# Batch 0's output projection moved into the end of batch 1's attention, in a six-sublayer decoder kernel

## The chip, the cores and the metric

The kernel runs on one NeuronCore of a Trainium2 chip. The metric is device time of one execution in microseconds (us); below, PE is the matmul engine TensorE, DVE is VectorE, ACT is ScalarE, POOL is GpSimd and SP is SyncE, whose queue issues most of the transfers. Each engine runs its own instruction stream in order, and streams meet only at semaphores: an instruction waits until a counter has reached a value, and raises another counter when it ends.

## What is computed

Two decoder layers over x of shape (2, 512, 256), with a context of shape (2, 1024, 256). Each of the six sublayers adds its output to x and normalises the sum over the last axis:

```python
x = _layernorm(x + _L0_attn_ref(x, ...))            # attention among the 16 heads of one row
x = _layernorm(x + _L0_xattn_ref(x, ctx, ctx, mask, pad, Wq, Wk, Wv, Wo))   # 16 heads, 1024 keys
x = _layernorm(x + _L0_ffn_ref(x, w_gate, w_up, w_down))   # quantised gated MLP
x = _layernorm(x + _L1_attn_ref(x, ...))            # causal, 16 heads, 512 keys, projection W_proj
x = _layernorm(x + _L1_xattn_ref(ctx, x, wq, wk, wv))
x = _layernorm(x + _L1_ffn_ref(x, ...))             # routed to 8 experts
```

Two things matter here. Both attentions end with `out @ Wo.T` (or `W_proj`) on the whole 256-wide row, so a row's projection needs all 16 heads of that row, but nothing of another row or batch. And the MLP that follows the first of them begins with `scale = max(|x|) / 32767` over the whole of x, so nothing of it can be rounded before the last row is normalised.

## The kernel before

Rows are held as NT = 8 tiles of 128 (`X[:, i, :]`); tiles 0 to 3 (QT = 4) are batch 0 and tiles 4 to 7 are batch 1. There are four attention passes in `passes`: x0 and x1 (cross attention of layer 0, batch 0 and 1, "full", 1024 keys) and s0 and s1 (causal self attention of layer 1). `attend(p)` is written once per engine. A pass goes over 8 pairs of heads, 8 score tiles (j = 0 to 7) per pair, and is software-pipelined: PE computes scores (`score`), DVE adds the mask and takes the row's extreme (`row_max`), ACT takes the exponential (`exp`), PE transposes the probabilities (`turn`), ACT and DVE copy them out of PSUM (`out_pT`), PE multiplies by the values (`values`), ACT copies the result (`out_oT`), PE transposes it back (`back`), and DVE sums it into `osum` (`finish`). When a pass has all its heads, DVE's `normalise_heads` divides and writes `att`, and raises the counter `pass`. Pass x1 follows x0 without a break, so the heads of batch 0 are finished and normalised while batch 1 is still in its first pair; after the last pair of x1 the pipeline drains with nothing beside it.

After x1, PE transposes two of the MLP's weight matrices (`weights_transposed`, six groups of four 128x128 blocks, copied out by ACT's `wT_out`), waits for `pass` 2 and runs `project_all`: for each tile i, transpose `att` (ACT's `turned_att_pair` copies it to `attT`), multiply by the projection weights, and let DVE's `residual` add the result to X and take its moments (three linked instructions). `ln_step` does the normalisation in two halves: after tile 3 and tile 7 DVE writes the variances, POOL raises them to the power -1/2 (`rstd_half`), and `ln_rows` scales four tiles. `ln_transposes` on PE and `xT_out` on ACT turn X into `xT`. Two products of context and weights for layer 1's cross attention (`ahead_value(0, 0)` and `ahead_value(1, 1)`) stand between and after these transposes; the first argument is a running number that picks a PSUM bank and that ACT's `ahead_out` repeats. Then DVE finds the largest |x| (`amax`), PE spreads it over the partitions (`amax_spread(0)`), DVE rounds x, and PE begins the MLP's `gate_up`.

After s1 the same `project_all` stands with `wproj1`, without the weight transposes, then `ln_transposes(3, ...)` and `x_score(0)`.

`mm` is at L574 and ACT's `copy` at L1065, so most matmuls and copies carry those lines; they are told apart by their tiles.

Of the kernel before, what the change touches and what calls it, by code (L numbers as in the profile page):

```python
# [18 lines left out]
P = 128  # L19
# [29 lines left out]
def build(nc, t, out):  # L49
    ctx = ExitStack()  # L50
    with ctx:
# [289 lines left out]
        def turned_att_pair(act, copy, i, key):  # L341
            of_rows(act, "aT_ready", key, i + 1)
            wait(act, sg("y" + key), i - 1)
            copy(attT[:, i % 2, :, :], ps[4 + i % 2][:, 0:2 * P].rearrange("p (c n) -> p c n", c=KC))\
                .then_inc(sg("aT_copied"), 1)
# [226 lines left out]
        def _(pe):  # L572
# [61 lines left out]
            def project_all(w, key):  # L634

                def turn(i):
                    of_rows(pe, "aT_copied", key, i - 1)
                    for c in range(KC):
                        m = pe.transpose(ps[4 + i % 2][:, c * P:c * P + P], att[:, i, c * P:c * P + P], ident[:])
                    m.then_inc(sg("aT_ready"), 1)  # L640
                turn(0)
                for i in range(NT):
                    if i + 1 < NT:
                        turn(i + 1)
                    of_rows(pe, "aT_copied", key, i + 1)
                    wait(pe, sg("added" + key), i - 1)
                    for c in range(KC):
                        m = mm(ps[6 + i % 2][:, 0:D], attT[:, i % 2, c, :], w[:, c, :], c == 0, c == KC - 1)
                    m.then_inc(sg("y" + key), 1)
# [102 lines left out]
            def attend(p):  # L752
# [56 lines left out]
                halves = p["kb"] // 4  # L809
                if not p["prev"]:  # L810
# [3 lines left out]
                def body(i, last):  # L814
# [3 lines left out]
                    for j in range(8):  # L818
# [24 lines left out]
            weights_transposed(0, ((0, FC, KC), (1, FC, KC)))  # L843
            pe.wait_ge(sg("pass"), 2)
# [33 lines left out]
            def gate_up(n):  # L878
# [5 lines left out]
                if n == 2:  # L884
                    pe.wait_ge(sg("ahead_copied"), 2)
# [20 lines left out]
            for g in range(3):  # L906
                ahead_key(2 + g, 1, g)
# [1151 lines left out]
```

## Time and profile before

| | us |
|---|---|
| median of 3 runs | 913.82 (910.6 to 914.27) |
| the profiled execution | 914.28 |
| its span | 912.5 |
| PE busy | 780.8 (86%) |
| DVE busy | 679.8 (75%) |
| ACT busy | 477.6 (52%) |
| POOL busy | 257.4 (28%) |
| mean granted PE clock | 0.962 of full |

The profiled execution took 914.28 us by the clock of the runs and 912.5 us as a span of instructions; 1.8 us lie around the span. No engine is busy throughout, so the time is set by a chain that changes engines. The timeline of one engine lists instructions by start, with the length of each merged group and, in brackets, how long the engine had been idle before it and which instruction released it. The start of one group minus the start of the next is what the engine really spends; the printed length of a matmul includes a pipeline latency that overlaps the next.

### The profile page before, as it was taken

What the parts mean: (1) busy time and instruction counts of PE and PEld (TensorE: products, weight loads), DVE (VectorE), ACT (ScalarE), POOL (GpSimd) and SP (SyncE); (2) the same over time, 40 slices, a digit from 0 to 9 for tenths busy, and PEclk for the clock granted to TensorE, in tenths of its full rate; (3) what the DMA queues carried; (4) which work ended last, traced back from release to release, by engine and by line L of the source; (5) the groups of instructions that cost most, each with busy time, mean ns of one, the idle gap of its engine ahead of it and who ended that gap; (6) DMA issues with size and microseconds to landing.
All of it is one profiled execution on the core that took longest, in us unless ns stands there. A gap on an engine that the chain in (4) does not pass through costs nothing.

```text
span 912.5 us, 13799 instructions
## 1 busy us (share of the span) xinstructions
PE 780.8 (86%) x4418; PEld 503.0 (55%) x4418; DVE 679.8 (75%) x1303; ACT 477.6 (52%) x828; POOL 257.4 (28%) x241
## 2 busy tenths in 40 slices
PE   5687886679999998999997999898899997999880
PEld 2555664435555555555555545684555555567670
DVE  4999999669889889998885649855888886444225
ACT  0021112228878877788783465725788883322220
POOL 0615426443555570024200446410001000000304
PEclk9799999779999999999999999999999999999995
DMA  8301101531132132111104100037511110000323
GB/s 271 112 1 46 47 1 46 182 126 46 63 106 73 61 121 101 33 39 29 35 14 139 46 1 1 20 94 257 170 58 58 53 36 1 1 1 3 126 99 98
DMA packets 50899, 64.18 MB, mean 70 GB/s; under 512 B 4320, under 2 KB 42432, under 8 KB 50592
## 3 DMA queue, kind: packets, MB, share of 16 engines
q1 hardware_dynamic: 49792, 61.44, 20.7%
q0 software_dynamic: 768, 2.10, 0.7%
q8 instruction: 27, 0.44, 0.2%
q14 instruction: 24, 0.20, 0.1%
q10 hardware_dynamic: 288, 0.00, 0.0%
HBM read 40.46 MB, written 19.92 MB: 66 GB/s over the span
## 4 chain that ended last, share of the span: by engine, by line
PE 57%; DVE 21%; ACT 10%; issue 7%; POOL 2%; DMA 1%; ACTq 0%; SPq 0%; POOLq 0%; DVEq 0%
PE psum L574 38%; PE psum L783 15%; ACT R L1180 5%; DVE R L248 4%; DVE R L256 4%; DVE R L1451 3%; ACT R L1065 3%; PE psum L805 2%; DVE small L1607 1%; DVE R L1677 1%; POOL R L2008 1%; DVE X L1425 1%; DVE stats L1418 1%; DVE X L1413 1%; POOL slot_in L2003 1%
## 5 line engine op out<-in xcount | busy, mean ns | idle before, releaser
L1180 ACT ACTIVATE R<-R,negm 128x1024 f32<-128x1024 f32 (+4 forms) x256 | 213.3, 852 | 27.9 <-DVE negm L1523 15.4
L783 PE MATMUL psum<-ident_s,R 128*128 128x128 f32 x1344 | 191.7, 275 | 24.8 <-ACT R L1065 13.8
L783 PEld LDWEIGHTS psum<-ident_s,R 128*128 128x128 f32 x1344 | 154.9, 141 | 72.9 <-ACT R L1180 45.9
L1065 ACT ACTIVATE R<-psum 128x512 f32<-128x512 f32 (+3 forms) x273 | 140.7, 521 | 91.5 <-PE psum L574 45.5
L1536 DVE COPY R<-psum 128x512 f32<-128x512 f32 (+1 forms) x192 | 122.8, 640 | 3.2 <-PE psum L783 2.9
L574 PE MATMUL psum<-qks 96*128 96x512 bf16 (+3 forms) x384 | 115.1, 355 | 3.4 <-DVE R L1703 1.8
L574 PE MATMUL psum<-R,vst 128*32 128x512 f32 x768 | 102.1, 604 | 0.0
L1934 POOL COPY vst<-R 128x128 f32<-128x128 f32 (+2 forms) x64 | 18.1, 285 | 294.4 <-PE psum L574 231.9
L1526 DVE CUSTOM_DVE_ANT_0 R<-psum,R 128x1024 f32<-128x1024 f32 x64 | 77.9, 1219 | 20.3 <-issue 11.9
L574 PEld LDWEIGHTS psum<-qks 96*128 96x128 bf16 x384 | 32.3, 98 | 81.5 <-DVE negm L1526 51.7
L574 PE MATMUL psum<-R,ident_s 128*128 128x256 f32 x256 | 63.3, 410 | 16.0 <-DVEq L1414 8.8
L1523 DVE CUSTOM_DVE_ANT_0 R<-psum,causal_s 128x128 f32<-128x128 f32 (+3 forms) x128 | 59.5, 485 | 16.8 <-issue 15.6
L574 PEld LDWEIGHTS psum<-R,ident_s 128*128 128x128 f32 x256 | 52.5, 207 | 26.7 <-DVE R L256 11.0
L1837 POOL TENSOR_TENSOR rstd<-small 128x4 f32<-128x4 f32 x12 | 16.3, 1355 | 151.7 <-DVE small L1432 151.7
L1132 ACT ACTIVATE R<-R 128x256 f32<-128x256 f32 x8 | 3.3, 416 | 101.9 <-DVE R L1456 101.9
L1065 ACT ACTIVATE work<-psum 128x512 f32<-128x512 f32 x64 | 38.3, 598 | 34.6 <-PE psum L574 33.6
L574 PE MATMUL psum<-wqkv,xT_s 128*128 128x384 f32 (+1 forms) x96 | 36.6, 515 | 11.6 <-DMA R<-in_L_bout 9.2
L1526 DVE CUSTOM_DVE_ANT_0 R<-psum,cs 128x1024 f32<-128x1024 f32 x32 | 39.0, 1218 | 5.9 <-issue 5.8
L1526 DVE CUSTOM_DVE_ANT_0 R<-psum,xT_s 128x1024 f32<-128x1024 f32 x32 | 39.2, 1224 | 5.5 <-issue 2.8
L248 DVE TENSOR_TENSOR R<-R 128x4096 f32<-128x4096 f32 x8 | 39.1, 4884 | 4.7 <-ACT R L1065 4.5
L805 PE MATMUL psum<-ident_s,work 128*128 128x128 f32 x256 | 38.6, 273 | 2.3 <-ACT work L1065 2.1
L1607 DVE TENSOR_REDUCE small<-R 128x1 f32<-128x1024 f32 x24 | 29.3, 1220 | 12.4 <-ACT R L1065 11.8
(285 smaller groups left out, 1281.7 us busy)
## 6 DMA issues: line engine op xcount, KB each, us to landing
qks<-q_parts SPq DMA_DIRECT2D x64, 96.0 KB
qks<-k_parts SPq DMA_DIRECT2D x32, 192.0 KB
R<-in_W SPq DMA_DIRECT2D x2, 2048.0 KB, 8.3
qks<-k_parts SPq DMA_DIRECT2D x32, 96.0 KB
q_parts<-R SPq DMA_DIRECT2D x7, 384.0 KB, 2.6
R<-in_ctxT SPq DMA_DIRECT2D x1, 2048.0 KB, 9.3
R<-in_attn_mask SPq DMA_DIRECT2D x1, 2048.0 KB, 8.8
q_parts<-R SPq DMA_DIRECT2D x7, 256.0 KB, 3.0
```

The lines of the kernel that those rows point to most:

```text
L248: return eng.tensor_tensor(prodA.rearrange("p (h g d) -> p h g d", h=H, g=H)[:, h0:h1], q[:, h0:h1].unsqueeze(2).broadcast_to([P, n, H, HD ...
L256: return eng.tensor_tensor(prodB.rearrange("p (g h d) -> p g h d", g=H, h=H)[:, :, h0:h1], esc.rearrange("p (h g) -> p g h", h=H)[:, :, h0 ...
L574: return pe.matmul(o, l, r, start=a, stop=z, skip_group_check=True)
L783: m = pe.transpose(ps[bank][:, k * P:k * P + P], prob_of(p, j)[:, (k0 + k) * P:(k0 + k) * P + P], ident[:])
L805: m = pe.transpose(ps[7][:, q * P:q * P + P], otT[:, q * P:q * P + P], ident[:])
L1065: return act.activation(o, i, ACT.Copy)
L1180: act.activation(prob_of(p, j)[:, 0:w], tneg[j % 4][:, 0:w], ACT.Exp, bias=negm[:, j % 4:j % 4 + 1], scale=-1.0).then_inc(sg("exped"), 1)
L1451: link(dve.tensor_reduce(ssc, prodA.rearrange("p (n d) -> p n d", d=HD), AX, ALU.add))
L1523: m = dve.tensor_tensor_reduce(tneg[j % 4][:, 0:w], ps[b0][:, 0:w], mk, 1.0, HUGE, ALU.add, ALU.min, negm[:, j % 4:j % 4 + 1])
L1526: m = dve.tensor_tensor_reduce(tneg[j % 4], score_pair[j % 2], mk, 1.0, HUGE, ALU.add, ALU.min, negm[:, j % 4:j % 4 + 1])
L1536: dve.tensor_copy(pT[j // 4][:, k0:k0 + nk, (j % 4) * P:(j % 4) * P + P], ps[bank][:, 0:nk * P].rearrange("p (k q) -> p k q", k=nk))\
L1607: return dve.tensor_reduce(scl(c), src, AX, ALU.max, apply_absolute_value=True)
```

## The change

The time-ordering alone changes; the same projections, transposes and sums are done.

- Tiles 0 to 3 are turned, projected and added at the end of pass x1 (key "1") and of pass s1 (key "3"), in five steps `first_rows(0)` to `first_rows(4)` that stand between the last instructions of the drain. Step k turns tile k and projects tile k - 1. They use PSUM banks 0 to 3, the score banks, so that steps 0 and 1 also wait for the last scores to have been read (`maxed`).
- DVE adds tiles 0 and 1 between the last two `finish`, and tiles 2 and 3 after `normalise_heads`. Only tiles 4 to 7 remain in `project_second`.
- The largest |x| is taken in two halves of four tiles: the first while DVE would wait for POOL's second `rstd_half`, the second at the old place.
- The weight transposes move from before the projections to between the transposes of x's tiles 0 to 3 and those of tiles 4 to 7, with a wait for ACT's copies in front.
- `ahead_value(1, 1)` becomes `ahead_value(15, 1)` and moves to just before `amax_spread(4)`, late in the MLP; the running numbers between shift by one. `ahead_value(0, 0)` now stands behind all transposes of x.

```diff
+            def turn_att(i, key):
+                of_rows(pe, "aT_copied", key, i - 1)
+                for c in range(KC):
+                    m = pe.transpose(ps[(0 if i < QT else 4) + i % 2][:, c * P:c * P + P],
+                                     att[:, i, c * P:c * P + P], ident[:])
+                m.then_inc(sg("aT_ready"), 1)
+
+            def project_att(i, w, key):
+                of_rows(pe, "aT_copied", key, i + 1)
+                wait(pe, sg("added" + key), i - 1)
+                for c in range(KC):
+                    m = mm(ps[(2 if i < QT else 6) + i % 2][:, 0:D], attT[:, i % 2, c, :], w[:, c, :], c == 0, c == KC - 1)
+                m.then_inc(sg("y" + key), 1)
...
+                def first_rows(step):
+
+                    key, w = ("1", wo0) if p["full"] else ("3", wproj1)
+                    if step == 0:
+                        pe.wait_ge(sg("pass"), passes.index(p))
+                        since(pe, p, "maxed", 8 * H // 2 - 1)
+                    if step < QT:
+                        turn_att(step, key)
+                    if step == 1:
+                        since(pe, p, "maxed", 8 * H // 2)
+                    if step > 0:
+                        project_att(step - 1, w, key)
...
+                        if last and not p["next"] and j >= 6:
+                            first_rows(j - 6)
                 over_pairs(pe, body, p)
                 if not p["next"]:
                     back(p, H // 2 - 1, 0)
+                    first_rows(2)
                     for half in range(halves):
                         values(p, H // 2 - 1, 1, half)
+                    first_rows(3)
                     back(p, H // 2 - 1, 1)
+                    first_rows(4)
                     since(pe, p, "summed", H)
...
-            weights_transposed(0, ((0, FC, KC), (1, FC, KC)))
-            pe.wait_ge(sg("pass"), 2)
...
-            project_all(wo0, "1")
+            pe.wait_ge(sg("pass"), 2)
+            project_second(wo0, "1")
             ln_transposes(1, 0, QT)
+            of_norm(pe, "xT_copied", 1, QT)
+            weights_transposed(0, ((0, FC, KC), (1, FC, KC)))
+            ln_transposes(1, QT, NT)
             pe.wait_ge(loaded["xw"], 48)
             pe.wait_ge(loaded["xctx"], 16)
             ahead_value(0, 0)
-            ln_transposes(1, QT, NT)
-            ahead_value(1, 1)
...
             for g in range(6, 8):
-                ahead_value(8 + g, g)
+                ahead_value(7 + g, g)
+            ahead_value(15, 1)
             pe.wait_ge(sg("ahead_copied"), 16)
             amax_spread(4)
...
                 if not p["next"]:
                     out_pT(p, H // 2 - 1, 7)
+                    turned_att_pair(act, copy, 1, key)
                     if p["full"]:
                         out_oT(p, H // 2 - 1, 0)
+                    turned_att_pair(act, copy, 2, key)
                     out_oT(p, H // 2 - 1, 1)
+                    turned_att_pair(act, copy, 3, key)
...
                     finish(p, H // 2 - 1, 0)
+                    first_row(0)
+                    first_row(1)
                     finish(p, H // 2 - 1, 1)
                     normalise_heads(p)
+                    for i in range(QT):
+                        if i > 1:
+                            first_row(i)
+                        ln_step(n, i)
...
-            link(amax(AMX, X[:].rearrange("p t n -> p (t n)")))
-            scale_of(0, AMX, 1, None)
+            amax_rows(1)
+            scale_of(0, AMX, 2, None)
```

How the order changes at three places. First PE, from the last pair of pass x1 into what follows it. The transposes of `R` are `turn`, the matmuls with `vst` are `values`, those of `work` are `back`; `att` and `attT` belong to the projection. Before:

```order
L783 MATMUL psum<-ident_s,R 128x128 x8
L574 MATMUL psum<-R,vst 32x512 x4
L805 MATMUL psum<-ident_s,work 128x128 x4
L574 MATMUL psum<-R,vst 32x512 x8
L805 MATMUL psum<-ident_s,work 128x128 x4
L716 MATMUL psum<-ident_s,R 128x128 x12
L716 MATMUL psum<-ident_s,downT 128x128 x12
```

After, at the same place:

```order
L637 MATMUL psum<-ident_s,att 128x128 x2
L788 MATMUL psum<-ident_s,R 128x128 x8
L574 MATMUL psum<-R,vst 32x512 x4
L637 MATMUL psum<-ident_s,att 128x128 x2
L574 MATMUL psum<-wo,attT 128x256 x2
L810 MATMUL psum<-ident_s,work 128x128 x4
L637 MATMUL psum<-ident_s,att 128x128 x2
L574 MATMUL psum<-wo,attT 128x256 x2
L574 MATMUL psum<-R,vst 32x512 x8
L637 MATMUL psum<-ident_s,att 128x128 x2
L574 MATMUL psum<-wo,attT 128x256 x2
L810 MATMUL psum<-ident_s,work 128x128 x4
```

Four turns and three projections now stand ahead of the last `back`, and the fourth projection behind it.

Second DVE, from the last copy of a probability tile to the first tile of batch 1. The reductions into `osum` are `finish`; `rden` and `att` are `normalise_heads`. Before:

```order
L1544 TENSOR_REDUCE osum<-psum 128x4x17 x2
L1552 RECIPROCAL rden<-osum 128x64
L1553 TENSOR_TENSOR att<-osum,rden 128x1024
L1413 TENSOR_TENSOR X<-X,psum 128x256
L1418 BN_STATS stats<-X 128x6
L1419 BN_AGGR mv<-stats 128x2
```

After:

```order
L1578 TENSOR_REDUCE osum<-psum 128x4x17
L1445 TENSOR_TENSOR X<-X,psum 128x256
L1450 BN_STATS stats<-X 128x6
L1451 BN_AGGR mv<-stats 128x2
L1445 TENSOR_TENSOR X<-X,psum 128x256
L1450 BN_STATS stats<-X 128x6
L1451 BN_AGGR mv<-stats 128x2
L1578 TENSOR_REDUCE osum<-psum 128x4x17
L1586 RECIPROCAL rden<-osum 128x64
L1587 TENSOR_TENSOR att<-osum,rden 128x1024
L1445 TENSOR_TENSOR X<-X,psum 128x256
```

The three instructions of a tile stand twice between the two reductions; two more tiles follow `att`.

Third PE again, from the last projections of key "1" to the spread of the largest |x| (`work,ones`). Before:

```order
L574 MATMUL psum<-wo,attT 128x256 x4
L728 MATMUL psum<-ident_s,X 128x128 x8
L574 MATMUL psum<-cs,R 128x256 x4
L728 MATMUL psum<-ident_s,X 128x128 x8
L574 MATMUL psum<-cs,R 128x256 x4
L574 MATMUL psum<-work,ones 128x128
```

After:

```order
L574 MATMUL psum<-wo,attT 128x256 x4
L733 MATMUL psum<-ident_s,X 128x128 x8
L721 MATMUL psum<-ident_s,R 128x128 x12
L721 MATMUL psum<-ident_s,downT 128x128 x12
L733 MATMUL psum<-ident_s,X 128x128 x8
L574 MATMUL psum<-cs,R 128x256 x4
L574 MATMUL psum<-work,ones 128x128
```

One context product (`cs,R`) has left, and 24 weight transposes have come in between the two groups of x's tiles. POOL's and SP's streams keep their order; both wait for `pass` 2 at an old place.

## Rows read from the trace of the kernel before

**Rows 1.** The page: chain of waits by engine; group of half-size maxima.
```profile
PE 57%; DVE 21%; ACT 10%; issue 7%; POOL 2%; DMA 1%; ACTq 0%; SPq 0%; POOLq 0%; DVEq 0%
...
L1607 DVE TENSOR_REDUCE small<-R 128x1 f32<-128x1024 f32 x24 | 29.3, 1220 | 12.4 <-ACT R L1065 11.8
```
**Rows 2.** Timeline of PE after pass x1: start, length, what, idle before.
```profile
480.44 0.66 PE L805 MATMUL psum<-ident_s,work 128*128 128x128 f32 x4 [0.72 <-ACT work L1065]
481.02 1.92 PE L574 MATMUL psum<-R,vst 128*32 128x512 f32 x16
483.66 0.66 PE L805 MATMUL psum<-ident_s,work 128*128 128x128 f32 x4 [0.72 <-ACT work L1065]
484.85 1.09 PE L716 MATMUL psum<-ident_s,R 128*128 128x128 f32 x8 [0.53 <-DVE osum L1544]
...
489.44 0.66 PE L639 MATMUL psum<-ident_s,att 128*128 128x128 f32 x4 [0.69 <-ACT R L1065]
490.35 1.13 PE L574 MATMUL psum<-wo,attT 128*128 128x256 f32 x4 [0.25 <-ACT attT L1065]
491.32 0.38 PE L639 MATMUL psum<-ident_s,att 128*128 128x128 f32 x2
491.54 1.03 PE L574 MATMUL psum<-wo,attT 128*128 128x256 f32 x4
492.40 0.38 PE L639 MATMUL psum<-ident_s,att 128*128 128x128 f32 x2
...
499.88 1.10 PE L574 MATMUL psum<-wo,attT 128*128 128x256 f32 x4 [1.50 <-DVEq L1414]
500.82 0.60 PE L728 MATMUL psum<-ident_s,X 128*128 128x128 f32 x4
...
502.29 1.89 PE L574 MATMUL psum<-cs,R 128*128 128x256 f32 x8
...
508.55 0.49 PE L574 MATMUL psum<-work,ones 128*128 128x128 f32 x2 [0.34 <-DVE work L1614]
```
**Rows 3.** Timeline of DVE over the same stretch.
```profile
485.42 1.22 DVE L1553 TENSOR_TENSOR att<-osum,rden 128x1024 f32<-128x1024 f32 x1
491.59 0.42 DVE L1413 TENSOR_TENSOR X<-X,psum 128x256 f32<-128x256 f32 x1 [4.95 <-PE psum L574]
...
492.83 0.42 DVE L1413 TENSOR_TENSOR X<-X,psum 128x256 f32<-128x256 f32 x1
...
497.97 1.38 DVE L1425 TENSOR_SCALAR X<-X,mv,rstd 128x256 f32<-128x256 f32 x4
...
504.29 1.38 DVE L1425 TENSOR_SCALAR X<-X,mv,rstd 128x256 f32<-128x256 f32 x4 [1.13 <-POOL rstd L1837]
...
509.08 0.29 DVE L1620 TENSOR_REDUCE small<-psum 128x1 f32<-128x128 f32 x1 [0.58 <-PE psum L574]
```
**Rows 4.** Timelines of ACT and, last row, of POOL over the same stretch.
```profile
479.78 0.60 ACT L1065 ACTIVATE work<-psum 128x512 f32<-128x512 f32 x1 [0.87 <-PE psum L574]
...
502.21 0.66 ACT L1065 ACTIVATE xT_s<-psum 128x256 f32<-128x256 f32 x2 [0.31 <-PE psum L728]
...
503.24 1.01 POOL L1837 TENSOR_TENSOR rstd<-small 128x4 f32<-128x4 f32 x1 [5.38 <-DVE small L1432]
```
**Rows 5.** Timeline of PE at the last scale of the MLP.
```profile
588.52 0.46 PE L574 MATMUL psum<-work,ones 128*128 128x128 f32 x2 [2.41 <-DVE work L1614]
```
**Rows 6.** Timelines of PE and DVE after pass s1.
```profile
760.06 0.66 PE L805 MATMUL psum<-ident_s,work 128*128 128x128 f32 x4 [0.71 <-ACT work L1065]
763.18 0.63 PE L639 MATMUL psum<-ident_s,att 128*128 128x128 f32 x4 [2.47 <-DVE att L1553]
...
777.98 3.70 PE L574 MATMUL psum<-R,xT_s 128*128 128x512 f32 x8 [0.47 <-ACT xT_s L1065]
...
761.81 1.22 DVE L1553 TENSOR_TENSOR att<-osum,rden 128x1024 f32<-128x1024 f32 x1
```
**Rows 7.** A window of 6 us: busy time by engine, granted PE clock, DMA.
```profile
764.00:770.00 6.00, 5.93 (x23) 4.88 (x24) 2.77 (x8) 1.44 (x5) 0.00 (x0) 0.72 0.00 0
```

More of the change, by code:

```diff
@@ L343, in turned_att_pair @@
             wait(act, sg("y" + key), i - 1)
-            copy(attT[:, i % 2, :, :], ps[4 + i % 2][:, 0:2 * P].rearrange("p (c n) -> p c n", c=KC))\
+            copy(attT[:, i % 2, :, :], ps[(0 if i < QT else 4) + i % 2][:, 0:2 * P].rearrange("p (c n) -> p c n", c=KC))\
                 .then_inc(sg("aT_copied"), 1)
@@ L632, in mixed_projected, with project_second @@
                 mm(ps[6][:, 0:D], ones_rows, bias_rows[:, 3 * D:4 * D], False, True).then_inc(sg("y0"), 1)
[L634 to L642, printed above, removed]
-                    if i + 1 < NT:
[L644 to L649, printed above, removed]
+            def turn_att(i, key):
[10 more added lines that the diff above has]
+                m.then_inc(sg("y" + key), 1)
+            def project_second(w, key):
+                turn_att(QT, key)
+                for i in range(QT, NT):
+                    if i + 1 < NT:
+                        turn_att(i + 1, key)
+                    project_att(i, w, key)
             def mix_sum(i):
@@ L1197, in out_oT @@
                     copy(otT[:], ps[6][:]).then_inc(sg("oT_copied"), 1)
+                key = "1" if p["full"] else "3"
                 def body(i, last):
@@ L1220, in body @@
                             out_oT(p, i, 0)
+                        if last and not p["next"] and j == 7:
+                            turned_att_pair(act, copy, 0, key)
                 if not p["full"] and not p["prev"]:
@@ L1337, in _ @@
             attend(passes[3])
-            for i in range(NT):
+            for i in range(QT, NT):
                 turned_att_pair(act, copy, i, "3")
@@ L1426, in ln_rows, with ln_step @@
                         .then_inc(sg("normed"), 1)
-            def ln_step(k, i):
+            def ln_step(k, i, between=None):
                 if i % 4 == 3:
@@ L1436, in ln_step @@
                 if i == NT - 1:
+                    if between:
+                        between()
                     ln_rows(k, 1)
@@ L1597, in _ @@
             attend(passes[1])
-            for i in range(NT):
-                residual(i, 1, ps[6 + i % 2][:, 0:D], sg("y1"), i + 1, "1")
-                ln_step(1, i)
-            xTf = xT[:].rearrange("p c n -> p (c n)")
             scl = lambda c: small[:, c:c + 1]
@@ L1607, in amax, with amax_rows @@
                 return dve.tensor_reduce(scl(c), src, AX, ALU.max, apply_absolute_value=True)
+            def amax_rows(g):
+                link(amax(AMX + g, X[:, QT * g:QT * g + QT, :].rearrange("p t n -> p (t n)")))
+            for i in range(QT, NT):
+                residual(i, 1, ps[6 + i % 2][:, 0:D], sg("y1"), i + 1, "1")
+                ln_step(1, i, lambda: amax_rows(0))
             spread = [0]
@@ L1707, in _ @@
             attend(passes[3])
-            for i in range(NT):
+            for i in range(QT, NT):
                 residual(i, 3, ps[6 + i % 2][:, 0:D], sg("y3"), i + 1, "3")
```

36 lines of the change are left out of this document (19 added, 17 removed).

## Prediction, made before the changed kernel was run

> **What bounds the kernel now.** I first read the page: the chain of work that ended last lies 57% on PE, 21% on DVE and 10% on ACT [rows 1]. No engine sets the time alone, so what the change is worth must be read at the two places that it touches, from the timelines of single engines.
>
> After pass x1 [rows 2 to 4] the chain drains engine by engine. PE ends the `values`, ACT copies them (0.60 us), PE turns them back; each of the two `back` stands behind 0.72 us of idle PE. DVE ends `att` at 485.42 + 1.22 = 486.64 us. PE is then inside the weight transposes, which run from 484.85 to 489.44 us (4.59 us with ACT's copies), so the projections begin 2.8 us after `att` is there. From 491.59 us DVE sets the pace: 1.24 to 1.25 us per tile (491.59 to 492.83) against 1.08 us for PE's turn and projection (491.32 to 492.40). PE even waits 1.50 us for DVE before the last projection. Then come `ln_rows` (504.29), the maximum, and at 508.55 the matmul that spreads it. After pass s1 [rows 6] it is the same without the weights: `att` ends at 763.03, `x_score(0)` starts at 777.98, and PE is the bound from there.
>
> So the stretches from `att` to the next dense PE work are 508.55 - 486.64 = 21.91 us and 777.98 - 763.03 = 14.95 us. Half of the tiles in them belong to batch 0, whose `att` has long been ready.
>
> **The price: the drain gets longer.** Ahead of the last `finish` PE now has four turns of 0.22 us (491.32 to 491.54) and three projections of 0.86 us (491.54 to 492.40) [rows 2], 3.5 us in all. Two idle gaps of 0.72 us can take some. I walk it through with the old times:
>
> - Turn 0 moves the last `turn` and the last first-half `values` by 0.22 us; they end at 479.94 instead of 479.72 (that is 0.06 before ACT's copy at 479.78 [rows 4]). Turn 1 and projection 0 follow and keep PE until 480.96. ACT now copies `attT` of tile 1 ahead of `work`, which costs it some 0.4 us plus its wait for turn 1, so `back` starts at about 481.3: 0.9 us late.
> - Turn 2 and projection 1 add 1.08 us ahead of the 16 `values`, since ACT has nothing for PE there: start 482.9, 1.9 us late. They end at 484.85.
> - Turn 3 and projection 2 last until 485.87. ACT's copy of `work` needs 0.6 us and is over by 485.56, so they fill the second gap and overrun it by 0.3 us: second `back` at 485.87, 2.2 us late.
>
> Tiles 0 and 1 on DVE (2.5 us, 482.5 to 485.0) lie in an interval where DVE was idle, and are over before the last `finish`. So `att` of batch 1 ends 2.2 us later, at 488.85. After s1 the same walk gives 0.22 + 0.22 + 0.86 us before the first `back`, less 0.15 us of gap, then 0.9 for projection 1 with its turn net of the wait for a copy, then 0.3: 2.4 us late, `att` at 765.40. The bounds of this term are 0.8 us (turn 0 and one more copy on ACT of at most 0.6 us; all else hides) and 8.5 us (four times the 2.12 us that a tile takes in series from turn to DVE: 0.91 us from 489.44 to 490.35, 1.24 us from 490.35 to 491.59). I take 2.2 and 2.4, since PE work without waits is what the rows show there.
>
> **The gain after pass x1.** PE turns tile 4 at 489.0 (0.15 us after `att`, as 763.18 stands after 763.03 [rows 6]); its sum is ready for DVE at 489.0 + 0.91 + 1.24 = 491.15. DVE spends 488.9 to 491.4 on tiles 2 and 3, so it no longer waits 4.95 us for PE [rows 3]. Tile 4 starts at 491.46, `ln_rows` at 492.8 (1.31 us later, as before), tiles 5 to 7 at 494.06, 495.30 and 496.55, variances at 497.8. POOL's power takes 0.25 + 1.01 us [rows 4]; DVE fills that time with the first half maximum (1.22 us [rows 1]), so only the second half, again 1.22 us, is left behind `ln_rows`, where the whole took about twice that. `ln_rows` 499.1, second maximum 500.5, and the spread is ready at 502.3 on DVE's side: 6.2 us early.
>
> PE is later. Its last projection needs tile 5 added (before: `ln_rows` at 497.97 plus 1.29, plus 0.62 us makes 499.88), so 494.7. Transposes of tiles 0 to 3 start at 495.6 (+0.94) and take 1.47 us (500.82 to 502.29 [rows 2]); the copies are over 0.6 us later [rows 4], at 497.7. Only now come the weights, 4.59 us with nothing to hide them: 502.3. Transposes of tiles 4 to 7: 503.8. `ahead_value(0, 0)`, 1.73 us net of latency: 505.5. So the spread starts at 505.5 instead of 508.55, and **3.0 us are gained**, half of what DVE alone would give: the weights, which covered a wait before, have become the path. DVE's next step, rounding, needs the copy of `xT` (504.4) and the scale (506), and the MLP shifts as a block.
>
> **The late product.** `ahead_value(15, 1)` costs PE 1.73 us, and ACT 0.60 us for its copy, ahead of `amax_spread(4)`, where PE was idle for 2.41 us [rows 5]. With its latency that needs 2.5 us: 0.1 us shows. If the cover were gone it would cost 2.5 us.
>
> **The gain after pass s1.** DVE: tiles 2 and 3 until 767.9, tile 4 at 768.0, `ln_rows`, tile 5 at 770.6. PE's last projection at 770.6 + 0.62 = 771.2, transposes at 772.2, `x_score(0)` at 772.2 + 1.47 + 0.6 = 774.3 instead of 777.98. **3.7 us are gained**. The transposes of tiles 4 to 7 wait for rows normalised by 777.0 and are reached at 777.8, so what follows shifts by the same.
>
> **Sum.** -3.0 + 0.1 - 3.7 = -6.6 us. Against the profiled execution: 914.28 - 6.6 = 907.7. The median of the runs lies 0.46 us under that execution, so the time predicted for the median is 907.2 us, 0.7% less.
>
> Other terms are zero. SP's loads behind `pass` 2 start 2.2 us later; the first that PE needs (`xw`) is needed at 503.8 instead of 502.3. POOL's later work follows the MLP. The split maximum and the new bank numbers add no instruction but the second reduction.
>
> **TensorE's clock.** From 764 to 770 us the granted clock was 0.72 on average; as it has only the levels 2.4 and 1.2 GHz, 3.4 of these 6 us ran at the lower one [rows 7], after PE had been idle 0.71 us and then 2.47 us [rows 6]; after pass x1, with gaps of 0.72, 0.53 and 0.69 us, the projections ran at their full pace (1.08 us each). By the walk above the changed order leaves PE idle for 1.7 to 2.3 us before tile 4 and for 1.7 us before the last projection. The Trainium skill ("TensorE: Matmul & The Clock Gate", Part 1: The HAM clock gate) says that an idle array is throttled to half its clock and that activity releases it. By that rule each new gap may bring the slow level, which is rival A; the trace shows both outcomes.
>
> **The rivals.**
>
> A. *The clock falls in the new gaps, ahead of dense work.* The half-speed stretch after s1 now costs little, because DVE sets the pace. Moved onto `x_score(0)` or the first `gate_up`, where PE is the bound, a stretch like it (3.4 us at half speed [rows 7]) costs 1.7 us, and both 3.4 us. Time: 913.8 - 6.6 + 3.4 = 910.6. For it: those gaps; against it: the gap before tile 4 is shorter than the 2.47 us, and PE works at full pace right before it.
>
> B. *One place gives nothing.* If PE's path after x1 stretches by 3 us more (ACT's handshakes in the weights, the late product uncovered), only the second place counts: 913.8 - 3.7 = 910.1. For it: that path has no slack and three engines on it; against it: each piece has its own measured row.
>
> C. *The drain is serial.* If every inserted step waits for its copy and DVE's sum, `att` comes 8.5 us late at each place. From `att` on, the changed order needs 505.5 - 488.85 = 16.65 and 774.3 - 765.4 = 8.9 us, which saves 5.3 + 6.0 = 11.3 us. It pays only while the two delays together stay under 11.3 us; at 17 us the kernel takes 913.8 + 5.7 = 919.5 and is slower. Against it: step k projects the tile that step k - 1 turned, so its copy has a whole block of `back` or `values` to finish in.
>
> D. *The inserted work hides* (delay 0.8 us at each place): 913.8 - 6.6 - 3.0 = 904.2. For it: the gaps are there; against it: PE is dense between them.
>
> **How the numbers follow.** Forecast 0.60, A 0.13, B 0.12, C 0.05, D 0.10. A measurement of this kernel can tell about 0.5% from no change, which is 4.6 us or 909.3 us. Forecast and D lie under it; but the forecast's own spread (plus or minus 1.5 us) reaches 908.7, so nearly all of it counts as faster: 0.69. A and B are within 0.5%: 0.25. Slower is C with a remainder: 0.06. The range goes from D to just over A, 904.0 to 911.3.
>
> **What would show it.** In the profile after: the last write of `att` in x1 some 2.2 us and in s1 some 2.4 us late against the `values` before it; no wait of DVE for PE at tiles 2 to 4; PE in weight transposes while DVE has already written `work` for the spread and waits 3 us; the spread 3.0 us earlier; at the MLP's last scale PE idle close to zero; `x_score(0)` 6.6 us earlier than 777.98. Wrong would be: `att` late by more than 4 us, a granted clock of 0.5 inside `gate_up` or `x_score`, or PE's wait at the last scale replaced by DVE's wait for PE.

## The result, and the profile after

| | before | changed |
|---|---|---|
| median of 9 runs each, us | 913.82 (910.6 to 915.91) | 907.63 (906.07 to 909.37) |
| ratio, 95% interval | | 0.9931 (0.9916 to 0.9946) |
| span of the profiled execution, us | 912.5 | 906.0 |

The kernel is 6.2 us faster, with an interval from 4.9 to 7.7 us; 907.2 was forecast. In two later groups of runs, on chip 0 and on chip 12, the changed kernel came out at 0.9914 (0.9879 to 0.9949) and 0.9948 (0.9928 to 0.9967), which is 7.9 and 4.8 us: the gain is clear of zero each time, its size only to within a few microseconds.

First the timeline of PE after pass x1 in the changed kernel, which answers to [rows 2]: start, length, what, idle time before it.

```profile
479.12 0.66 PE L810 MATMUL psum<-ident_s,work 128*128 128x128 f32 x4
479.61 0.38 PE L637 MATMUL psum<-ident_s,att 128*128 128x128 f32 x2
479.83 1.03 PE L574 MATMUL psum<-wo,attT 128*128 128x256 f32 x4
480.79 1.92 PE L574 MATMUL psum<-R,vst 128*32 128x512 f32 x16
...
483.78 0.60 PE L810 MATMUL psum<-ident_s,work 128*128 128x128 f32 x4
484.22 1.03 PE L574 MATMUL psum<-wo,attT 128*128 128x256 f32 x4
486.89 0.63 PE L637 MATMUL psum<-ident_s,att 128*128 128x128 f32 x4 [1.64 <-issue]
...
492.50 1.10 PE L574 MATMUL psum<-wo,attT 128*128 128x256 f32 x4 [1.43 <-DVEq L1446]
...
495.55 1.09 PE L721 MATMUL psum<-ident_s,R 128*128 128x128 f32 x8 [0.47 <-ACT xT_s L1090]
...
500.13 0.66 PE L733 MATMUL psum<-ident_s,X 128*128 128x128 f32 x4 [0.69 <-ACT R L1090]
...
501.72 1.97 PE L574 MATMUL psum<-cs,R 128*128 128x256 f32 x8
503.52 0.39 PE L574 MATMUL psum<-work,ones 128*128 128x128 f32 x2
```

The two gaps of 0.72 us ahead of the `back` matmuls are gone, filled by turns and projections. The weight transposes now run from 495.55 to 500.13, 4.58 us, with nothing beside them on PE's way to the spread at 503.52. DVE over the same stretch, against [rows 3]:

```profile
485.56 1.23 DVE L1587 TENSOR_TENSOR att<-osum,rden 128x1024 f32<-128x1024 f32 x1
486.70 0.42 DVE L1445 TENSOR_TENSOR X<-X,psum 128x256 f32<-128x256 f32 x1
...
489.29 0.42 DVE L1445 TENSOR_TENSOR X<-X,psum 128x256 f32<-128x256 f32 x1
...
495.71 1.22 DVE L1643 TENSOR_REDUCE small<-X 128x1 f32<-128x1024 f32 x1
...
499.87 0.29 DVE L1657 TENSOR_SCALAR work<-ident_s,small 128x128 f32<-128x128 f32 x1
503.95 0.29 DVE L1663 TENSOR_REDUCE small<-psum 128x1 f32<-128x128 f32 x1 [3.79 <-PE psum L574]
```

DVE no longer waits after `att` (4.95 us before): tiles 2 and 3 follow at once, tile 4 at 489.29. It has everything ready for the spread at 500.16 and then waits 3.79 us for PE. After pass s1, against [rows 6], PE and, last row, DVE:

```profile
759.82 0.60 PE L810 MATMUL psum<-ident_s,work 128*128 128x128 f32 x4
760.25 1.03 PE L574 MATMUL psum<-wout,attT 128*128 128x256 f32 x4
762.91 0.63 PE L637 MATMUL psum<-ident_s,att 128*128 128x128 f32 x4 [1.63 <-issue]
...
771.55 3.70 PE L574 MATMUL psum<-R,xT_s 128*128 128x512 f32 x8 [0.47 <-ACT xT_s L1090]
...
761.59 1.23 DVE L1587 TENSOR_TENSOR att<-osum,rden 128x1024 f32<-128x1024 f32 x1
```

And the MLP's last scale on PE, against [rows 5]:

```profile
582.29 1.89 PE L574 MATMUL psum<-cs,R 128*128 128x256 f32 x8
584.90 0.46 PE L574 MATMUL psum<-work,ones 128*128 128x128 f32 x2 [0.73 <-ACT wq L1090]
```

The moved product at 582.29 has taken the idle time. PE still waits 0.73 us there, for ACT's copy of it, and starts 0.15 us after DVE is ready, as before.

**Where the time went.** Two traces cannot be subtracted instant by instant, because identical code does not take identical time. So I cut them at landmarks that both have. P runs from the last `back` that stands before the drain of x1 (474.98 before, 472.83 after) to the spread of the largest |x|. Q runs from the last `back` before the drain of s1 (754.29, 751.47) to `x_score(0)`.

| stretch | before | changed | difference |
|---|---|---|---|
| start to P, same instructions | 474.98 | 472.83 | -2.15 |
| P | 33.57 | 30.69 | -2.88 |
| spread to gate_up | 2.89 | 2.80 | -0.09 |
| M: gate_up to the MLP's last scale | 77.08 | 78.58 | +1.50 |
| last scale to Q | 165.77 | 166.57 | +0.80 |
| Q | 23.69 | 20.08 | -3.61 |
| rest | 134.52 | 134.45 | -0.07 |

P and Q make 6.49 of the 6.5 us. The other terms, up to 2.2 us each, happen to cancel in this pair of traces. (M is the same code but for the moved product and the numbers of PSUM banks.)

### The profile page after: what moved, and what is told of

It reads as the page before. It is cut to its first block, busy times and chain, and to the rows that moved or that the text cites. A ratio compares the mean times of both kernels' runs of the same rounds, so it can differ in the third digit from the quotient of the medians.

```text
span 906.0 us, 13805 instructions
## 1 busy us (share of the span) xinstructions
PE 777.0 (86%) x4418; PEld 500.7 (55%) x4418; DVE 678.7 (75%) x1304; ACT 477.1 (53%) x828; POOL 256.4 (28%) x241
## 4 chain that ended last, share of the span: by engine, by line
PE 59%; DVE 20%; ACT 10%; issue 7%; POOL 2%; DMA 2%; ACTq 0%; SPq 0%; POOLq 0%; DVEq 0%
PE psum L574 40%; PE psum L788 15%; ACT R L1205 5%; DVE R L248 4%; DVE R L1485 4%; DVE R L256 4%; ACT R L1090 3%; PE psum L810 2%; POOL R L2051 1%; ACT xT_s L1090 1%; DVE X L1457 1%; POOL slot_in L2046 1%; PE psum L1000 1%; DMA R<-in_L_bout 1%; DVE X L1445 1%
## 5 line engine op out<-in xcount | busy, mean ns | idle before, releaser
L574 PE MATMUL psum<-R,ident_s 128*128 128x256 f32 x256 | 58.8, 389 | 16.6 <-DVE R L256 8.5
L574 PEld LDWEIGHTS psum<-R,ident_s 128*128 128x128 f32 x256 | 49.3, 195 | 25.9 <-DVE R L256 10.3
L1643 DVE TENSOR_REDUCE small<-R 128x1 f32<-128x1024 f32 x24 | 29.3, 1220 | 12.4 <-ACT R L1090 11.8
```

The lines of the kernel that those rows point to most:

```text
L574: return pe.matmul(o, l, r, start=a, stop=z, skip_group_check=True)
L1643: return dve.tensor_reduce(scl(c), src, AX, ALU.max, apply_absolute_value=True)
```

## The experiments

All are timed beside the kernel before, and each left one trace. The table gives the distances of that trace and the ratio of the runs.

| kernel | start to P | P | M | Q | ratio to before |
|---|---|---|---|---|---|
| before | 474.98 | 33.57 | 77.08 | 23.69 | 1 |
| changed | 472.83 | 30.69 | 78.58 | 20.08 | 0.9931 |
| changed, chip 0 | 469.54 | 30.56 | 78.59 | 20.07 | 0.9914 |
| changed, chip 12 | 474.98 | 30.55 | 77.08 | 20.25 | 0.9948 |
| only after x1 | 475.16 | 30.56 | 77.09 | 23.67 | 0.9987 (0.9963 to 1.0011) |
| only after s1 | 473.55 | 33.58 | 77.05 | 20.44 | 0.9955 (0.9932 to 0.9978) |
| product back | 471.43 | 32.28 | 77.08 | 20.08 | 0.9956 (0.9929 to 0.9983) |
| serial steps | 474.74 | 34.79 | 77.09 | 24.25 | 1.0021 (0.9993 to 1.0050) |
| weights first | 474.50 | 31.61 | 78.61 | 20.08 | 0.9941 (0.9916 to 0.9967) |
| weights in the gaps | 475.16 | 27.95 | 79.78 | 20.08 | 0.9908 (0.9874 to 0.9942) |
| lighter drain | 474.24 | 27.45 | 77.07 | 19.56 | 0.9893 (0.9855 to 0.9930) |
| lighter drain, chip 12 | 473.68 | 27.85 | 78.60 | 19.62 | 0.9910 (0.9885 to 0.9935) |
| columns dealt out | 467.13 | 27.75 | 80.34 | 19.55 | 0.9963 (0.9947 to 0.9978) |

"Only after x1", "only after s1", "product back" and "serial steps" ran on chip 12; "weights first", "weights in the gaps", "lighter drain" and "changed, chip 0" on chip 0; the last group, "changed, chip 12", "lighter drain, chip 12" and "columns dealt out", on chip 12 again, later. Ratios are best compared inside a group: between groups the ratio of the changed kernel itself went from 0.9914 to 0.9948.

**Each place alone.** For "only after x1" the drain of s1 gets its old form:

```diff
                 def first_rows(step):
+                    if not (p["full"]):
+                        return
...
-            project_second(wproj1, "3")
+            project_all(wproj1, "3")
```

with the same condition on ACT's and DVE's first tiles (the PSUM banks of tiles 0 to 3 stay those of the change). For "only after s1" the condition is turned round, and weights, products and the maximum after x1 are as before.

> The part after pass s1 is undone: tiles 0 to 3 are turned, projected and added after the pass there, as before the change. The part after x1 stays whole. Two distances in the trace are compared, since they do not contain the rest of the kernel: P, from the last `back` before the drain of x1 to the matmul that spreads the largest |x| (33.57 us before, 30.69 changed), and Q, from the last `back` before the drain of s1 to x_score(0) (23.69 before, 20.08 changed). My theory (both places earn apart, 3.0 and 3.7 us): P 30.7, Q 23.7, time 913.8 - 2.9 = 910.9. Rival B (one place gives nothing in the runs, because PE's path after x1 gives its gain back in the MLP): time 913.8, although P is short. Third theory (the places are worth nothing apart and the whole 6.2 us come from elsewhere, the clock of stretches that the change does not touch): time anywhere from 908 to 914 with P and Q as said.

> The part after pass x1 is undone whole (projections, weight transposes, both context products, one maximum over all eight tiles), the part after s1 stays. My theory: P 33.6, Q 20.1, time 913.8 - 3.6 = 910.2. Rival B: 907.6, as this would be the one place that earns. Third theory (elsewhere): 908 to 914.

The distances came out as expected: P 30.56 and Q 23.67 with the first part alone, P 33.58 and Q 20.44 with the second. An undone place has its old length to 0.02 us (33.58 against 33.57, 23.67 against 23.69). In the runs the first part alone gave 0.9987, 1.2 us, where 2.9 were expected; its interval reaches 0.9963 and so holds the expectation, but also zero. The second gave 0.9955 for an expected 0.9961. Together that is 5.3 us, beside 6.2 for both at once. Rival B, that one place gives nothing, does not hold for the second place. For the first the runs alone would not exclude it; against it stand the distance P, and M, in which the gain would have been given back (77.09 us, and 77.08 before). The third theory, that the whole gain comes from elsewhere, allowed any time from 908 to 914 us, and both times, 911.8 and 910.4 us, lie in that range too. What speaks against it is that P and Q change each only when its own place is changed, and that the changed kernel gained in all three groups of runs.

**The second product back at its old place.**

```diff
             ahead_value(0, 0)
+            ahead_value(1, 1)
...
-            ahead_value(15, 1)
             pe.wait_ge(sg("ahead_copied"), 16)
```

> Of the changed kernel one edit is undone: the second context product stands again ahead of the spread of the largest |x|, behind the first, with its old running number. My theory (PE is the path there, and late in the MLP the product is covered but for 0.1 us): P grows by 1.7 to 32.4, PE idles 2.4 us again at the MLP's last scale, time 907.6 + 1.6 = 909.2. Rival (DVE bounds the spread, or the product costs the same wherever it stands): P stays 30.7 or the time stays 907.6.

PE at the spread and at the last scale, in this run:

```profile
503.71 0.38 PE L574 MATMUL psum<-work,ones 128*128 128x128 f32 x2
...
583.58 0.77 PE L574 MATMUL psum<-work,ones 128*128 128x128 f32 x2 [2.41 <-DVE work L1657]
```

P grew by 1.6 to 1.7 us (32.28 against 30.56 to 30.69), and the idle 2.41 us stand again at the last scale. M is 77.08 here and 77.09 in "only after x1", which has the product late: late, the product costs 0.01 us as far as M shows, and 0.04 us at most between any two traces with the same stretch at the lower clock (77.05 to 77.09). The ratio, 0.9956, lies 2.3 us above the 0.9931 of the changed kernel, where 1.6 are expected; its own interval reaches from -0.2 to 4.8 us above, and against the changed kernel's later 0.9948 on the same chip it is only 0.7 us. The runs do not show the 1.6 us; the distance P does.

**Serial steps in the drain,** rival C made real:

```diff
-                    if step == 1:
+                    if step == 0:
                         since(pe, p, "maxed", 8 * H // 2)
-                    if step > 0:
-                        project_att(step - 1, w, key)
+                    if step < QT:
+                        project_att(step, w, key)
```

> Of the changed kernel one thing is changed: each of the steps in the drain projects the tile that it has just turned, not the one of the step before, so PE waits for ACT's copy in every step, and the fourth projection stands ahead of the last `back`. This pays rival C's price on purpose. From the rows: 0.67 us more per step (0.89 from turn to projection instead of 0.22) and 0.86 us for the fourth projection, less what the gaps take: `att` some 3.4 us later than in the changed kernel at each place, P 34.1, Q 23.4, time 907.6 + 6.8 = 914.4, the time of before. The theory that the order inside the drain does not matter (ACT and DVE set its pace): time 907.6 to 908.6.

The edit also moves a wait for the last scores from step 1 to step 0, where the first projection now stands. PE in the drain of x1:

```profile
482.21 1.13 PE L574 MATMUL psum<-wo,attT 128*128 128x256 f32 x4 [0.47 <-ACT attT L1090]
483.18 0.60 PE L810 MATMUL psum<-ident_s,work 128*128 128x128 f32 x4
483.61 0.38 PE L637 MATMUL psum<-ident_s,att 128*128 128x128 f32 x2
484.79 1.10 PE L574 MATMUL psum<-wo,attT 128*128 128x256 f32 x4 [0.79 <-DVEq L1446]
...
488.73 1.13 PE L574 MATMUL psum<-wo,attT 128*128 128x256 f32 x4 [0.62 <-ACT attT L1090]
```

The projections of tiles 0, 1 and 3 now wait for a copy (0.56 us, not shown, 0.47 and 0.62 us), and that of tile 2 for DVE's sum of tile 0 (0.79 us), a wait that I had not counted. `att` starts 16.74 us after the landmark instead of 12.73 in x1 and 14.29 instead of 10.12 in s1: 4.0 and 4.2 us later, where 3.4 were expected. P and Q grew by 4.1 and 4.2 us, so all of a later `att` arrives in them. The ratio rose to 1.0021, by 8.2 us from 0.9931, or by 6.7 from the changed kernel's later 0.9948 on this chip: four projections in another place, and the gain is gone. That the order inside the drain does not matter is refuted. Not all of it is the price of waiting for copies: the fourth projection also moved ahead of the last `back`, and by its 0.86 us of PE it is some 1.7 of the 8.2 us, by estimate.

**The weights ahead of the wait for `att`.**

```diff
+            weights_transposed(0, ((0, FC, KC), (1, FC, KC)))
             pe.wait_ge(sg("pass"), 2)
             project_second(wo0, "1")
-            ln_transposes(1, 0, QT)
-            of_norm(pe, "xT_copied", 1, QT)
-            weights_transposed(0, ((0, FC, KC), (1, FC, KC)))
-            ln_transposes(1, QT, NT)
+            ln_transposes(1, 0, NT)
```

> The changed kernel with one thing different: the 24 weight transposes stand where they stood before the change, between the drain of x1 and the turn of tile 4, instead of between the transposes of x's first and last tiles. My theory (PE and DVE share the path there, so that neither place is free): the weights now fill the 1.6 us in which PE waits for `att` and overrun it by 2.8 us, DVE waits for tile 4 and is ready for the spread at +2.6 us, PE reaches the spread about 0.5 us earlier than in the changed kernel: P 30.2, time 0.5 us under the changed kernel. Rival (the weights are wholly on the path after the move and wholly covered before it, as if PE alone counted): P 26.1, time 4.6 us under. Rival (DVE alone counts): P 33.2, 2.6 us over.

PE and, last row, DVE:

```profile
491.29 0.66 PE L637 MATMUL psum<-ident_s,att 128*128 128x128 f32 x4 [0.69 <-ACT R L1088]
...
501.58 2.23 PE L733 MATMUL psum<-ident_s,X 128*128 128x128 f32 x8 [2.40 <-DVE X L1454]
503.61 2.66 PE L574 MATMUL psum<-cs,R 128*128 128x256 f32 x8
...
493.45 0.42 DVE L1442 TENSOR_TENSOR X<-X,psum 128x256 f32<-128x256 f32 x1 [2.41 <-PE psum L574]
```

DVE waits 2.41 us for tile 4, and its side of the spread is 2.4 us later than in the changed kernel (2.6 expected). PE reached the spread at 31.61 us where 30.2 was expected. Its transposes of tiles 4 to 7 start 27.08 us after the landmark, 0.3 us later than 30.2 leaves room for. Then the last two groups took 4.53 us (501.58 to 506.11) where the same work takes 3.39 us in the changed kernel (500.13 to 503.52). They ran at the lower clock (3.4 us of it, from about 501.7), after 2.40 us of idle PE, 1.14 us longer; the first 0.3 us remain unexplained. So neither place is free, as my theory has it. But the advantage of 0.5 us that it gave to the old place did not show: rival A's mechanism took 1.1 us at this spot, and without it P would have been about 30.5, level with the changed kernel's 30.56. The runs (0.9941 beside 0.9914 for the changed kernel in the same group) are 2.5 us over it where 0.5 us under was expected, with intervals that overlap. Both simple theories, 26.1 for PE alone and 33.2 for DVE alone, are out.

**The weights in the gaps.** A function `weight_groups(first, last)` takes them group by group:

```diff
+            weight_groups(0, 2)
             pe.wait_ge(sg("pass"), 2)
-            project_second(wo0, "1")
+            project_second(wo0, "1", lambda: weight_groups(2, 4))
+            pe.wait_ge(sg("wT_copied"), 4)
             ln_transposes(1, 0, QT)
             of_norm(pe, "xT_copied", 1, QT)
-            weights_transposed(0, ((0, FC, KC), (1, FC, KC)))
+            weight_groups(4, 6)
```

> The changed kernel with the six groups of weight transposes dealt out: two in PE's wait for `att` (1.6 us), two in its wait for DVE ahead of the last projection (1.4 us), two behind the transposes of x's tiles 0 to 3. My theory (after the change PE is the path to the spread because of the weights, with DVE ready 3.3 us sooner): PE's path shortens by 2.8 us, P 27.9, DVE's wait for the spread falls from 3.8 to about 1 us, time 2.8 us under the changed kernel. Rival (the gaps are not free, because ACT's copies of the weights stand ahead of its copies of `attT`): P 29.5 or more.

PE's last three steps, and DVE at the spread:

```profile
494.84 1.10 PE L574 MATMUL psum<-wo,attT 128*128 128x256 f32 x4 [0.58 <-DVEq L1469]
...
503.11 0.38 PE L574 MATMUL psum<-work,ones 128*128 128x128 f32 x2
...
502.20 0.28 DVE L1680 TENSOR_SCALAR work<-ident_s,small 128x128 f32<-128x128 f32 x1
503.53 0.29 DVE L1686 TENSOR_REDUCE small<-psum 128x1 f32<-128x128 f32 x1 [1.04 <-PE psum L574]
```

P is 27.95 (27.9 expected) and DVE's wait is 1.04 us (about 1). The weights were the path. In the runs the gain over the changed kernel is 0.9908 against 0.9914, 0.5 us where 2.8 were expected, with intervals of 3 us to each side. Its trace spent 79.78 us in M: a stretch of 6.8 us at the lower clock lay further on than in the other traces, from 559.4, and cost 2.7 us. That the saving reaches the time is not shown by this pair; the next shows it only together with the lighter drain.

**A lighter drain** on top of that, at both places:

```diff
-                    if step < QT:
-                        turn_att(step, key)
+                    for i in ((0,), (1,), (), (2, 3), ())[step]:
+                        turn_att(i, key)
...
-                    if step > 0:
-                        project_att(step - 1, w, key)
+                    for i in ((), (0,), (1,), (), (2, 3))[step]:
+                        project_att(i, w, key)
```

ACT copies tile 2 behind, no longer ahead of, its last copy of `work`.

> As the run with the weights in the gaps, and the steps in the drain are dealt out anew at both places: turn 0; turn 1 and projection 0; projection 1 ahead of the last `values`; turns 2 and 3 ahead of the last `back`; projections 2 and 3 behind it, in PE's wait for `att`. My theory (the delay of `att` is the PE time that stands ahead of the last `back` beyond its two idle gaps): `att` some 0.6 us earlier than in the changed kernel at each place (12.1 instead of 12.7 us after the last `back` before the drain of x1, 9.5 instead of 10.1 in s1), P 27.6, Q 19.5, time 3.6 us under the changed kernel. Rival (ACT's copy or DVE's sums set `att`): no earlier, P 27.9 and Q 20.1.

PE around the last `back` of x1:

```profile
481.99 1.93 PE L574 MATMUL psum<-R,vst 128*32 128x512 f32 x16
483.84 0.66 PE L637 MATMUL psum<-ident_s,att 128*128 128x128 f32 x4
484.63 0.66 PE L822 MATMUL psum<-ident_s,work 128*128 128x128 f32 x4
485.12 1.89 PE L574 MATMUL psum<-wo,attT 128*128 128x256 f32 x8
486.85 1.04 PE L736 MATMUL psum<-ident_s,R 128*128 128x128 f32 x8
```

Two turns fit into the gap, and the two projections wait behind `back`, where PE had nothing to do. `att` starts at 12.22 and 9.61 us (12.1 and 9.5 expected; 12.73 and 10.12 in the changed kernel), P is 27.45 and Q 19.56. The ratio was 0.9893, 1.9 us under the changed kernel's where 3.6 were expected. Both ran again, on chip 12:

> The kernel with the lighter drain once more, on the same chip as the next: P 27.5, Q 19.6, 3.7 us under the changed kernel by the sum of both distances. If the traces' distances carry over to the runs, the two ratios to the kernel before differ by 0.004; if the rest of the kernel swallows them, by less than 0.001.

> The changed kernel as the companion of the two others: P 30.6, Q 20.1, about 6.3 us under the kernel before.

0.9910 against 0.9948, a difference of 0.0038 where 0.004 was expected: 3.5 us. The intervals (up to 0.9935, and from 0.9928) overlap a little; five of its six runs are faster than every run of the changed kernel (903.5 to 906.3 us against 907.7 to 911.1). On chip 0 the 1.9 us lie inside the noise. P was 27.85 this time, where 27.5 was expected:

```profile
499.73 1.97 PE L574 MATMUL psum<-cs,R 128*128 128x256 f32 x8 [0.19 <-DMA R<-in_ctxT]
```

PE now waits for the load of the context ahead of `ahead_value(0, 0)`, which starts 0.90 us after the transposes before it instead of 0.55. In "columns dealt out" it starts 0.80 us after them. With PE's path this short the load, which the forecast put at nothing, is next in line. The changed kernel on chip 0:

> The changed kernel itself, on the same chip as the three others, so that they can be compared with it: 6.2 us under the kernel before, P 30.7, Q 20.1. In the first trace of it one stretch at the lower clock lay inside the MLP's dense matmuls, where gate_up to the last scale took 78.6 us instead of 77.1 in the other traces. If that belongs to the change, it is 78.6 again; if it is where the lower clock happens to fall, 77.1.

M was 78.59 here, but 77.08 on chip 12, with the same instructions: the 1.5 us are not the change's.

**The one-column products dealt out.** In the changed kernel 32 matmuls with one column each stand in one piece between gate_up and the context products:

```profile
547.84 2.73 PE L574 MATMUL psum<-small,wqkv 128*128 128x1 f32 x24
550.44 1.42 PE L574 MATMUL psum<-small,wout 128*128 128x1 f32 x8
551.72 8.39 PE L574 MATMUL psum<-xT_s,cs 128*128 128x512 f32 x12
```

and a window of the changed kernel right behind (busy time of PE, PEld, DVE, ACT and POOL, then the granted clock, 0.50):

```profile
552.00:555.00 3.00, 3.00 (x4) 1.21 (x4) 2.93 (x3) 0.07 (x1) 2.84 (x3) 0.50 0.00 0
```

The edit, on top of the lighter drain:

```diff
                 gate_up(n)
+                if n >= 16:
+                    spectral(*((0, n - 16, n - 15) if n < 22 else (1, n - 22, n - 21)))

-            spectral(0)
-            spectral(1)
```

> As the run with the lighter drain, and the 32 matmuls of one column each (the products with `small`, 3.7 us in one piece, after which the granted clock was 0.5 for 3.4 or 6.8 us inside the dense context products in every trace so far) are dealt out in eights of four behind the last eight gate_up products. My theory (PE's clock falls because this piece hardly works the array, and the dense products behind it pay): no stretch at 0.5 between gate_up and the MLP's last scale, that distance 75.4 us instead of 77.1, or a little less gain where DVE is the bound there; time 1.5 us under the lighter drain. Rival (the clock falls there by itself, wherever the columns stand): a stretch at 0.5 there again and 77.1 us.

PE and, last row, DVE, which waits like this ahead of every second product:

```profile
542.33 0.50 PE L574 MATMUL psum<-small,wout 128*128 128x1 f32 x4
543.27 5.39 PE L574 MATMUL psum<-xT_s,cs 128*128 128x512 f32 x12 [0.44 <-ACT R L1107]
551.68 0.79 PE L574 MATMUL psum<-work,ones 128*128 128x128 f32 x2 [3.02 <-DVE work L1682]
...
537.86 1.23 DVE L1730 TENSOR_TENSOR R<-R 128x1024 f32<-128x1024 int16 x1 [0.59 <-POOL R L2036]
```

The twelve context products took 5.39 us, at full clock, with M at 80.34 and the ratio at 0.9963: the kernel became slower than without the edit (0.9910 on this chip). Each four columns cost PE 0.37 us (a spacing of 2.17 us where one gate_up product takes 1.80; eight times that is 2.9 us in all), and here they stand ahead of products whose maxima DVE takes one after the other. In the lighter drain DVE takes these without a pause; now it waits 0.6 us ahead of every second product, and its last maximum is 2.2 us later. DVE is the bound at the next scale, which comes 2.1 us later, and PE waits 3.02 us for it. The lower clock begins inside that wait, at 551.3, and lasts 3.4 us; the way from there to the last scale is 1.2 us longer. The expectation of 75.4 us missed by 4.9 us, because I had counted PE where DVE was the path. M explains 3.3 us; the medians lie 4.3 us apart (909.88 and 905.56), and the rest is open. The traced execution is also not a typical one: it took 901.91 us, 7.4 us less than the next of the thirteen, having run its first part in 467.13 us.

Nor does the full clock prove that dealing out is what kept it. My expectation said that the lower clock had followed the one piece in every trace so far; that was too much. In two of the traces with the piece whole it did not. In "serial steps" the same twelve products ran at full clock:

```profile
553.85 2.73 PE L574 MATMUL psum<-small,wqkv 128*128 128x1 f32 x24
556.44 1.03 PE L574 MATMUL psum<-small,wout 128*128 128x1 f32 x8
557.34 5.40 PE L574 MATMUL psum<-xT_s,cs 128*128 128x512 f32 x12
```

and M is 77.09 there, within the 77.05 to 77.09 of the six traces (before, and the changed kernel on chip 12, among them) with one stretch of 3.4 us at the lower clock in this place. A short stretch costs M nothing, since PE has to wait for DVE at the next scale anyway (1.41 us in "serial steps"). The four traces in which the stretch is 6.8 us long have an M of 78.6. The second trace in which the clock held here is "weights in the gaps"; there the stretch came 6.8 us long behind the next scale, and M was 79.78. So in the executions of the four traces the edit could gain 1.5 us at best, and in this trace it paid 3.3 us (80.34 against 77.07).

## Why the prediction was right, step by step

- **What bounds.** PE, then DVE, then PE's weights: each wait stood where it was put. DVE's wait of 4.95 us is gone, and PE is the path to the spread.
- **The price of the drain.** `att` 2.2 us later in x1 and 2.4 in s1 was the working; 2.29 (12.73 against 10.44 us after the landmark) and 2.60 (10.12 against 7.52) were measured. The single steps fit as well: first `back` 0.9 late and 0.83 measured, `values` 1.9 and 1.92, second `back` 2.2 and 2.27. PE work without a wait in it can be priced from start-to-start distances; the printed lengths would have given 0.16 us too much for every turn (0.38 instead of 0.22) and 0.17 for every projection (1.03 instead of 0.86). One sum in the working is off by a trifle: 0.91 and 1.24 make 2.15 us, not 2.12, so that the upper bound of this term is 8.6 us.
- **After x1.** -3.0 foretold, -2.88 in the first trace and -3.01 or -3.02 in three others, all against the one trace of the kernel before. The exposed weights, 4.59 us, measured 4.58. DVE's side was put 6.2 us early; 6.2 is what came (500.16 - 472.83 = 27.33, against 33.5).
- **The late product.** 0.1 us foretold, 0.01 measured. PE idles 0.73 us there instead of the "close to zero" that was foretold, but for ACT's copy of the product itself.
- **After s1.** -3.7 foretold, -3.61 measured, and -3.62 and -3.44 in the other two traces of the changed kernel.
- **The sum.** -6.6 us foretold, -6.49 in the distances, -6.2 in the runs. The distances bear the terms out; that the time came within 0.5 us of the forecast is in part luck, since the other two groups of runs gave 7.9 and 4.8 us. Two of the signs were given as plain times: the spread 3.0 us earlier came 5.0 us earlier (503.52), 2.15 of them from before P, and `x_score(0)` 6.6 us earlier came 6.4 us earlier (771.55), near only because the other terms cancel.
- **Rival A.** Its mechanism exists. In the run with only the s1 part the lower clock fell on the projections after s1:

```profile
766.21 1.79 PE L574 MATMUL psum<-wout,attT 128*128 128x256 f32 x4 [0.25 <-ACT attT L1097]
...
768.23 1.88 PE L574 MATMUL psum<-wout,attT 128*128 128x256 f32 x4
```

  and cost 0.36 us of Q (20.44 against 20.08), because DVE sets the pace there; 0.17 us in the trace on chip 12. In the "weights first" run it cost 1.1 us. In no trace did it reach `x_score(0)` or `gate_up`. My price of 1.7 us per place was too high for these spots, and no trace shows it paid in full.
- **Rivals B, C and D.** B gave its chance to a stretch of PE that had no slack, and the stretch held. C became true only when the look-ahead by one step was taken out; `att` was then 6.3 us late in x1 and 6.8 in s1 against the kernel before (16.74 against 10.44, 14.29 against 7.52), where rival C had 8.5, so that its 919.5 us were about 916 (1.0021 times 913.8). D asked for two gaps to take more than they hold.

One statement was wrong: that the MLP "shifts as a block". In the first trace it took 1.50 us more than before, in that on chip 12 0.00: the stretch at the lower clock behind the one-column products was 6.8 us long in the one and 3.4 in the other. The forecast left out that the more than nine tenths of the kernel outside P and Q move by a few microseconds on their own, and relied on the medians of nine runs to average this.

## What to carry to other kernels

When work that is ready early is moved into a drain, price it by what stands ahead of the last link of the critical chain, beyond the idle gaps there; put a full step between an operation and whatever consumes its copy (taking that away, with one more projection ahead of the last link, cost 8.3 us in P and Q here), and let the second half of the moved work stand behind the last link, in the wait for it. What used to cover a wait becomes the path when the wait goes: deal it out into the gaps that the new order leaves. And compare traces by distances between landmarks: P of the changed kernel repeated to 0.14 us (30.55 to 30.69) and that of the lighter drain to 0.4 us (27.45 and 27.85), while whole runs of one kernel within one group spread over 3.3 to 11.8 us.

## What the runs showed of the hardware

- The first part of the kernel, up to the landmark of P, has the same instructions in all 13 traces and took 467.1 to 475.2 us. Within it, stretches at the lower granted clock lie at partly different places and add up to different lengths (about 37 us before, 27 us in the first trace of the changed kernel). The spread of 8 us is larger than the 6.2 us between the two kernels, and only many runs or local distances show that gap.
- A matmul of one column counts as busy PE in the profile (100% for 3.7 us). The clock fell to 1.2 GHz within or right behind the 32 of them in ten of the twelve traces in which they stand in one piece, for 3.4 us in six and for 6.8 us in four; in two it held, with the same instructions. Why it fell is not shown, and whether dealing them out keeps it up, one trace cannot say.
- What such a stretch costs depends on who sets the pace there: nothing for 3.4 us behind the one-column products, 1.5 us for 6.8 us there, 2.7 us for 6.8 us behind the next scale; 0.17 to 0.36 us on the projections after s1, where DVE takes 1.25 us per tile; 1.1 us in "weights first", ahead of the spread, where PE was the path.
